# Two attention stages of a fused two-layer kernel: groups interleaved, transposes, gate products and the first expert product placed anew

### Which function is being tuned?

```python
# linear attention: q_w, k_w, v_w, o_w = basis @ coeffs.T (1024 x 256)
scores = jnp.einsum('btc,bsc->bts', x @ q_w, x @ k_w) * decay_weights   # strictly causal
retrieved = jnp.einsum('bts,bsc->btc', scores, x @ v_w)
out = jnp.einsum('btc,vc->btv', retrieved, o_w) * out_scale
# expert-weighted attention, then experts
n1 = _layernorm(x, ln1_w, ln1_b)
rw = _gating(n1.reshape(b * t, c), smha_sim, smha_gates, MIN_ATT).reshape(b, t, -1)
q = jnp.einsum('btc,ech,bte->bth', n1, q_proj, rw)      # k and v alike
attn = jnp.einsum('bts,bsh->bth', jax.nn.softmax(scores, axis=-1), v)   # causal
attn_out = jnp.einsum('bth,ehc,bte->btc', attn, o_proj, rw)
hs = x + attn_out
n2 = _layernorm(hs, ln2_w, ln2_b)
rw2 = _gating(n2.reshape(b * t, c), moe_sim, moe_gates, MIN_MOE).reshape(b, t, -1)
inter = jax.nn.gelu(jnp.einsum('btc,eci->btei', n2, w1), approximate=False)
moe_out = jnp.einsum('btei,eic,bte->btc', inter, w2, rw2)
```

### What was edited?

In the linear attention the n3 statistics, scale, transposes and basis products of the next group are placed inside the n1 phase of this group, on all engines. The n1 scale is computed for pairs of tiles and not for four. `ps_lo` and the n1 transposes get two buffers each, on banks used by other tiles before, and the projection units are dealt out anew. The residual update of a tile follows the statistics of the next. In the expert-weighted attention the n2 transposes get a tile of their own in place of `ps_T`, the gate product stands ahead of the asc transposes, the asc transposes ahead of the value product, and on VectorE asc is made ahead of the statistics of the new row. The four parts of the first expert product, with their Gelu, are placed in the last four steps of the pipeline.

```diff
-            ps_lo = ps(y, "ps_lo", [128, 1024], F32)
+        with ExitStack() as y:
+            ps_lo = [ps(y, "ps_lo%d" % k, [128, 1024], F32) for k in (1, 0)][::-1]
...
-        ps_om = ps(z, "ps_om", [128, 1024], F32)
         ps_ag = ps(z, "ps_ag", [128, 512], F32)
+        with ExitStack() as y:
+            ps_om = ps(y, "ps_om", [128, 1024], F32)
+        with ExitStack() as y:
+            ps_om0 = ps(y, "ps_om0", [128, 512], F32)
+            ps_n2m = ps(y, "ps_n2m", [128, 1024], BF16)
...
             n1_transposes(p0)
             n1_transposes(p0 + 1)
+            if s4 > 0:
+                proj_unit(k + 26)
+            n1_gate(p0)
+            n1_transposes(p0 + 2)
+            n1_gate(p0 + 1)
+            if s4 > 0:
+                proj_unit(k + 27)
+            n1_transposes(p0 + 3)
+            if s4 < 3:
+                n3_transposes(p0 + 4)
+                n3_transposes(p0 + 5)
+            if s4 > 0:
+                proj_unit(k + 28)
+            n1_gate(p0 + 2)
+            if s4 < 3:
+                p_matmuls(p0 + 4)
+                n3_transposes(p0 + 6)
             n1_gate(p0 + 3)
...
+        def l1_update(p):
+            i, u = 15 - p, p % 4
+            v.wait_ge(s_r4, p + 1)
+            v.scalar_tensor_tensor(xrow(i), ps_lo[u % 2][:], rO[:, p:p + 1], xrow(i), ALU.mult,
...
+                half_stats(ps_lo[u % 2], u)
                 v.bn_aggr(mvO[:, 2 * p:2 * p + 2], bst[:, 12 * u:12 * u + 12]).then_inc(s_m4, 1)
+                if u > 0:
+                    l1_update(p - 1)
...
+            l1_update(p0 + 3)
+            if s4 < 3:
+                for u in range(4):
+                    n3_stats(p0 + 4 + u)
+            if s4 > 0:
+                proj_add(k + 26)
+            gate_evict(p0, ps_ng, p0)
+            gate_evict(p0 + 1, ps_ng, p0 + 1)
+            if s4 > 0:
+                proj_add(k + 27)
+            if s4 < 3:
+                n3_evict(p0 + 4)
+                n3_evict(p0 + 5)
+            if s4 > 0:
+                proj_add(k + 28)
+            gate_evict(p0 + 2, ps_ng, p0 + 2)
+            if s4 < 3:
+                n3_evict(p0 + 6)
             gate_evict(p0 + 3, ps_ng, p0 + 3)
+            if s4 > 0:
+                proj_add(k + 29)
+            if s4 < 3:
+                n3_evict(p0 + 7)
             gating(0, s4, rw1_tm)
+            if s4 > 0:
+                proj_add(k + 30)
+                proj_add(k + 31)
...
             if bg == 0:
                 t.wait_ge(s_ex, i + 1)
-                if i >= 4:
-                    t.wait_ge(s_e7, i - 3)
-                elif i >= 2:
-                    t.wait_ge(s_ate, i - 1)
+                t.wait_ge(s_ate, max(i - 1, 0))
...
+            elif i >= 2:
+                t.wait_ge(s_e7, i - 1)
             for e in range(8):
                 ins = t.matmul(ps_om[:, half * 512:(half + 1) * 512], afm[i % 2][:, e * 128:(e + 1) * 128],
...
             i = it - 4
             if 0 <= i < NT:
                 t.wait_ge(s_ap7, i + 1)
-                t.wait_ge(s_ate, min(it - 1, NT))
-                if it >= 5:
-                    t.wait_ge(s_e7, it - 4)
+                t.wait_ge(s_hs, min(it - 2, NT))
                 for c in range(ND):
-                    ins = t.transpose(ps_T[:, c * 128:(c + 1) * 128], tmh[i % 2][:, c * 128:(c + 1) * 128], idbf[:])
+                    ins = t.transpose(ps_n2m[:, c * 128:(c + 1) * 128], tmh[i % 2][:, c * 128:(c + 1) * 128], idbf[:])
                 ins.then_inc(s_t7, 1)
+            if it > NT:
+                moe_inner_part(0, it - NT - 1)
...
+                l1_rstd(p0 + u)
+                if u >= 2:
+                    n1_rstd(2 * s4 + u - 2)
+            if s4 < 3:
+                n3_rstd(s4 + 1)
```

More of the change, by code:

```diff
@@ L238, in build @@
             ps_t = [ps(y, "ps_t%d" % k, [128, 1024], BF16) for k in range(2)]
+            ps_n1 = [ps(y, "ps_n1%d" % k, [128, 1024], BF16) for k in range(2)]
         with ExitStack() as y:
             ps_dh = [ps(y, "ps_dh%d" % k, [128, 512], F32) for k in range(2)]
-            ps_lo = ps(y, "ps_lo", [128, 1024], F32)
+        with ExitStack() as y:
+            ps_lo = [ps(y, "ps_lo%d" % k, [128, 1024], F32) for k in (1, 0)][::-1]
             ps_pj = [ps(y, "ps_pj%d" % k, [128, 384], F32) for k in range(2)]
@@ L363, in top4, with mean2, var2 @@
         return bass.AP(tl, 32 * base + k, [[128, 128], [8, 4], [0, e]])
+    def mean2(tl, j):
+        return bass.AP(tl, 4 * j, [[32, 128], [2, 2]])
+    def var2(tl, j):
+        return bass.AP(tl, 4 * j + 1, [[32, 128], [2, 2]])
     def mean4(tl, base):
@@ L683, in n1_gate @@
                          0, ps_ng)
-        for s4 in range(5):
+        n3_transposes(0)
+        n3_transposes(1)
+        p_matmuls(0)
+        n3_transposes(2)
+        p_matmuls(1)
+        n3_transposes(3)
+        p_matmuls(2)
+        p_matmuls(3)
+        for s4 in range(4):
             k = 32 * (s4 - 1)
             p0 = 4 * s4
[L688 to L699, removed]
+            if s4 > 0:
+                proj_unit(k)
+                proj_unit(k + 1)
             for u in range(4):
@@ L776, in tensor_program @@
                 t.wait_ge(s_re, p + 1)
-                if p > 0:
-                    t.wait_ge(s_x3, p)
+                if u == 0:
+                    t.wait_ge(s_e5, p0)
+                elif u == 1:
+                    t.wait_ge(s_hu, min(p0 + 4, 15))
+                else:
+                    t.wait_ge(s_x3, p - 1)
                 for half in range(2):
                     for c in range(2):
-                        ins = t.matmul(ps_lo[:, half * 512:(half + 1) * 512], rfm[u][:, c * 128:(c + 1) * 128],
+                        ins = t.matmul(ps_lo[u % 2][:, half * 512:(half + 1) * 512], rfm[u][:, c * 128:(c + 1) * 128],
                                        Zb[:, c * 1024 + half * 512:c * 1024 + (half + 1) * 512],
@@ L785, in tensor_program @@
                 if s4 > 0:
-                    proj_unit(k + 20 + 2 * u)
-                    proj_unit(k + 21 + 2 * u)
+                    proj_unit(k + 18 + 2 * u)
+                    proj_unit(k + 19 + 2 * u)
             n1_transposes(p0)
             n1_transposes(p0 + 1)
[L790 to L796, removed]
-            n1_gate(p0 + 3)
+            if s4 > 0:
[15 more added lines that the diff above has]
+                n3_transposes(p0 + 6)
+            n1_gate(p0 + 3)
+            if s4 > 0:
+                proj_unit(k + 29)
+            if s4 < 3:
+                p_matmuls(p0 + 5)
+                n3_transposes(p0 + 7)
+                p_matmuls(p0 + 6)
+            if s4 > 0:
+                proj_unit(k + 30)
+            if s4 < 3:
+                p_matmuls(p0 + 7)
+            if s4 > 0:
+                proj_unit(k + 31)
+        for x in range(32):
+            proj_unit(96 + x)
         qk_transposes(15)
@@ L830, in o_proj, with moe_inner_part, moe_inner @@
             ins.then_inc(s_om, 1)
+        def moe_inner_part(n, ipr):
+            e, g_ = n // 4, n % 4
+            o = (e % 2) * 8192
+            k = 4 * n + ipr
+            if k % 16 == 0:
+                t.wait_ge(s_mw1[e % 2], 16 * (e // 2 + 1))
+            if k >= 2:
+                t.wait_ge(s_mg, k - 1)
+            for half in range(2):
+                ic = 2 * ipr + half
+                for cc in range(ND):
+                    ins = t.matmul(ps_i5[ipr % 2][:, half * 512:(half + 1) * 512],
+                                   w1b[:, o + cc * 1024 + ic * 128:o + cc * 1024 + (ic + 1) * 128],
+                                   act_fm[:, cc * T + g_ * 512:cc * T + (g_ + 1) * 512],
+                                   start=(cc == 0), stop=(cc == ND - 1))
+            ins.then_inc(s_mi, 1)
+        def moe_inner(n):
+            for ipr in range(4):
+                moe_inner_part(n, ipr)
         t.wait_ge(s_qke, 16)
@@ L855, in tensor_program @@
                 o_proj(it - 3, 1)
+            i = it - 5
+            if 0 <= i < NT:
+                t.wait_ge(s_e7, i + 1)
+                t.wait_ge(s_nge, 16 + i)
+                t.wait_ge(s_asc, min(it - 1, NT))
+                gate_matmuls(16 + i, n2_tok(i), 1, ps_ag[:, 128:264])
+            i = it - 2
+            if 0 <= i < NT:
+                t.wait_ge(s_asc, i + 1)
+                t.wait_ge(s_pte, cgrp[min(it, NT)])
+                for e in range(8):
+                    ins = t.transpose(ps_T[:, e * 128:(e + 1) * 128], asc[i % 2][:, e * 128:(e + 1) * 128], idbf[:])
+                ins.then_inc(s_att, 1)
+            i = it - 1
             if 0 <= i < NT:
                 t.wait_ge(s_pte, cgrp[i + 1])
[L858 to L861, removed]
+                t.wait_ge(s_asc, i)
+                if i >= 4:
+                    t.wait_ge(s_nge, 16 + i - 3)
                 for j in range(i + 1):
@@ L1123, in vector_program @@
         x2_make(12)
+        n3_evict(2)
         x2_make(13)
+        n3_evict(3)
         y_stats(14)
         y_stats(15)
[L1127 to L1128 removed]
         def proj_add(k):
```

(128 more changed lines are left out.)

75 lines of the change are left out of this document (17 added, 58 removed).

### Where does the old version spend its time?

The page is one execution under the profiler, slowest core; times in us unless marked ns, Lnnn a source line. Parts: engine busy times, 40 slices in busy tenths (PEclk is TensorE's granted clock), DMA queues, the critical chain, the costliest instruction groups (busy, mean ns, idle before and its releaser), DMA issues.

```text
span 2587.0 us, 34071 instructions; the slowest of 8 cores (2569.9 to 2587.0 us)
## 1 busy us (share of the span) xinstructions
PE 2160.3 (84%) x11840; PEld 1079.2 (42%) x11840; DVE 1148.2 (44%) x1888; ACT 736.2 (28%) x1093; POOL 304.5 (12%) x636
## 2 busy tenths in 40 slices
PE   3998895999999953658578566699999999999996
PEld 2444453444444422434345233344444444444442
DVE  5443865566666683455454445311221221221245
ACT  3454763333233212221311344411111111111122
POOL 3100532000000333111110000100000000000023
PEclk8998997999999985778789678799999999999998
DMA  6655765222222734000000500123121121311024
GB/s 160 101 108 128 250 219 158 70 67 82 66 77 71 95 105 69 1 33 17 17 34 1 98 1 1 20 47 65 26 40 33 33 46 21 65 33 33 33 82 147
DMA packets 98597, 177.92 MB, mean 69 GB/s; under 512 B 31728, under 2 KB 46080, under 8 KB 98432
## 3 DMA queue, kind: packets, MB, share of 16 engines
q0 software_dynamic: 64512, 66.68, 15.4%
q1 hardware_dynamic: 33920, 109.06, 13.2%
HBM read 199.88 MB, written 25.17 MB: 87 GB/s over the span
## 4 chain that ended last, share of the span: by engine, by line
PE 74%; DVE 10%; ACT 4%; issue 4%; DMA 3%; POOL 3%; DVEq 0%; POOLq 0%; ACTq 0%; SPq 0%
PE ps_m L921 15%; PE ps_i5a L903 9%; PE ps_h L563 8%; PE ps_i5b L903 8%; PE ps_y L585 8%; PE ps_qkv L406 7%; PE ps_pj L610 7%; DVE bst L942 4%; PE ps_om L827 3%; PE ps_o L484 2%; PE ps_s L466 1%; ACT q_fm L1553 1%; PE ps_w L519 1%; ACT n1b L1488 1%; DMA bq_pp<-L_attn_b_qkv 1%
## 5 line engine op out<-in xcount | busy, mean ns | idle before, releaser
L1319 DVE SCALAR_TENSOR_TENSOR X<-ps_m,rw_tm,X 128x512 f32<-128x512 f32 x256 | 190.9, 750 | 663.9 <-PE ps_m L921 663.9
L921 PE MATMUL ps_m<-w2b,hm 128*128 128x512 bf16 x2048 | 447.6, 379 | 2.1 <-DVE X L1319 2.1
L921 PEld LDWEIGHTS ps_m<-w2b,hm 128*128 128x128 bf16 x2048 | 200.0, 98 | 244.6 <-issue 3.5
L585 PE MATMUL ps_y<-w2c,hf 128*128 128x512 bf16 x1024 | 231.1, 383 | 21.8 <-DVE X L1109 21.8
L903 PE MATMUL ps_i5a<-q_fm,w1b 128*128 128x512 bf16 x1024 | 238.1, 387 | 7.6 <-ACT hm L1571 7.6
L563 PE MATMUL ps_h<-q_fm,w1c 128*128 128x512 bf16 x1024 | 233.7, 381 | 0.0
L903 PE MATMUL ps_i5b<-q_fm,w1b 128*128 128x512 bf16 x1024 | 231.5, 379 | 0.0
L1571 ACT ACTIVATE hm<-ps_i5a 128x1024 bf16<-128x1024 f32 x64 | 65.6, 1024 | 541.1 <-PE ps_i5a L903 541.0
L1109 DVE TENSOR_TENSOR X<-X,ps_y 128x512 f32<-128x512 f32 x224 | 152.5, 686 | 126.7 <-PE ps_y L585 126.4
L610 PE MATMUL ps_pj<-wqkv,n1b 128*128 128x384 bf16 x1024 | 197.3, 347 | 4.8 <-DVE acc L1140 4.8
L406 PE MATMUL ps_qkv<-n_fm,wbuf 128*128 128x512 bf16 x768 | 178.4, 389 | 9.6 <-DVE n_fm L959 9.6
(11 more groups left out here) (303 smaller groups left out, 2301.6 us busy)
## 6 DMA issues: line engine op xcount, KB each, us to landing
wabs<-L_ffn_W SPq DMA_DIRECT2D x64, 512.0 KB, 6.5
tw<-L_ffn_W SPq DMA_DIRECT2D x64, 512.0 KB, 3.7
w1b<-L_ffn_w POOLq DMA_DIRECT2D x8, 2048.0 KB, 14.0
w2b<-L_ffn_w POOLq DMA_DIRECT2D x8, 2048.0 KB, 13.9
xs<-L_attn_x SPq DMA_DIRECT2D x8, 1024.0 KB, 9.6
xin<-L_attn_x POOLq DMA_DIRECT2D x16, 512.0 KB, 9.0
x_sc<-xin POOLq DMA_DIRECT2D x16, 512.0 KB, 6.5
xr<-x_sc SPq DMA_DIRECT2D x16, 512.0 KB, 3.9
```

The costliest lines, as they stand in the source:

```text
L585: ins = t.matmul(ps_y[k % 3][:], hf[n % 2][:, ic * 512 + u * 128:ic * 512 + (u + 1) * 128], w2c[c % 2][:, ic * 1024 + half * 512:ic * 1024 ...
L921: ins = t.matmul(ps_m5[k % 4][:], hm[n % 2][:, ic * 512 + u * 128:ic * 512 + (u + 1) * 128], w2b[:, o + ic * 1024 + half * 512:o + ic * 10 ...
L1319: v.scalar_tensor_tensor(dd, ps_m5[k % 4][:], rw2_tm[:, i * 8 + e:i * 8 + e + 1], dd, ALU.mult, ALU.add).then_inc(s_mev, 1)
```

### How long did it take before?

| what | before |
|---|---|
| time, median of 3 | 2586.94 us |
| the profiled execution's own time | 2589.51 us |
| its span, slowest core | 2587.0 us |
| TensorE busy | 2160.3 us (84%) |
| VectorE busy | 1148.2 us (44%) |
| ScalarE busy | 736.2 us (28%) |
| GpSimd busy | 304.5 us (12%) |
| mean granted TensorE clock, slowest core | 0.914 |

### What was expected?

Both stretches were taken as bounded by TensorE waiting on short chains of other engines, not throughput. 75 + 15 (linear attention) + 36 + 16 (attention) = 142 us off 2586.94 gave 2445 us, between 2395 and 2510.

### What happened to the run time?

Run time went down by 4.4%.

| what | before | after |
|---|---|---|
| time, median | 2586.73 us | 2472.6 us |
| profiled execution's own time | 2589.51 us | 2471.61 us |
| span, slowest core | 2587.0 us | 2469.8 us |
| mean granted TensorE clock, slowest core | 0.914 | 0.943 |
| last feed-forward product to first score product | 471.2 us | 418.5 us |

The ratio of the times is 0.9557, 95% interval 0.9538 to 0.9576. Some executions ran at a lower clock on one die or both; the ratios and the times of the experiments leave them out, the two medians of this table do not.

The account below looks back on a forecast made before the run.

Parts of the forecast that it names:

- Two output tiles and the scale by pairs: Linear attention: a second ps_lo buffer and n1 scaling by pairs take 25 us each off waits of 33.5 and 52.6 us.
- The interleave of groups: Linear attention: next group's statistics and transposes behind this group's n1 work take 45 us off 50.5 us of layer-norm waits.
- new stalls: Linear attention: 20 us charged against the 95 us of waits counted off, leaving 75 us.
- The attention's waits: Expert-weighted attention: steps fall from about 15 to 12 us, 36 us over 12 steps; filling the last three gives 11 us.
- The fill: Last three attention steps: waits of 3.96, 3.89 and 3.54 us filled by the first expert product, 11 us off.
- The way to the other side: VectorE holding ps_pj, 30 us a group, and o_proj's bank wait, 2 us a step: about 2610 us; slower: chance 0.01.
- The clock: Denser TensorE work raises the granted clock: some 15 us back in the linear attention, 5 us in the expert-weighted attention.
- the boundary wait: Linear attention: TensorE waits 50.5 us for the layer norm ahead of a group, at three boundaries; 45 us forecast off.

### Why was the prediction right, and where its terms were not?

The forecast was 2445 us, a range of 2395 to 2510, for a measured 2472.6. Direction and range held; the gain was 114 us where 142 were added up.

**The main cause.** TensorE stood waiting in both stages on short chains through the other engines; the change took a good part of those waits away, and the granted clock rose where they went. The two parts of the change are independent: alone, that of the linear attention gave 2534.0 us and that of the expert-weighted attention 2528.5 us, where the whole change gave 2472.6 and the kernel before 2586.7. Each shortened its own stretch (471.2 to 411.6 us, and 277.2 to 218.2 us) and left the other within 0.2 us. In these two kernels, with all matmul records present, TensorE's idle time fell by 51.0 and 32.2 us and its busy time, for the same products, by 8.6 and 26.8 us.

A stretch differs by up to 11 us between the cores of one execution. By the medians of the eight cores the two stretches fell by 57 us (471.2 to 413.9) and 54 us (271.5 to 217.4); the numbers of the slowest core of each kernel are 53 and 60.

**Two output tiles and the scale by pairs: right in the main.** I had put 50 us on these, 25 on each. With two output tiles, tiles of their own for the n1 transposes and the scale by pairs, and the groups not interleaved, the stretch fell by 41 us, of which 29 were idle time and 12 busy time. The wait for the output tile went from 33.5 to 10.6 us, nearly the 25 forecast; that for the scaled n1 tile from 52.6 to 38.6 us, 14 in place of 25. The waits for the projection buffers rose meanwhile from 4.8 to 12.6 us.

**The interleave of groups: the step that failed.** The prediction took 45 us off the 50.5 us waited at group boundaries and charged 20 us of new stalls. The boundary waits did not go, they were cut small: 26.3 us in twelve pieces remain, so 24 us came off. New ones came to about 25 us: 16.9 us for projection buffers, where 4.8 were waited before, 13.4 us for the n1 eviction (1.3 before), and 5.5 us for VectorE's copy of q and k out of PSUM, less 4.5 us for the gate evictions before; 8 of these 25 came already with the output tiles alone. So the interleave brought 16 us by the medians (429.9 to 413.9), where 45 less 20 had been forecast. I had counted only VectorE's side of it. In the merged phase the next group's scaling (1.3 us a tile) queues on ScalarE behind the n1 evictions (eight instructions, 2.9 us a tile), and TensorE has just six projection units to fill the time. With the eight eviction instructions of a tile made one, which leaves out that layer norm's weight and bias, the stretch fell by a further 16 us, to 398.1 us.

**The attention's waits: right in kind, too large in size.** I forecast 3 us off each of twelve steps and 11 us from filling the last three, 47 us. TensorE's idle time in the stretch fell by 32.2 us. The two causes named were the right ones: the shared transpose tile, and asc, the weighted attention result, standing behind the statistics in VectorE's list. A transpose tile of its own, with all orders kept, took 16 us off the stretch and left 38.9 us of waiting for asc, which the new orders then removed (another 34 us in all). An ordinary step did lose its 3 us, 13.93 to 10.52. But one thing was missed: once in four steps the gating of four tiles stands on VectorE ahead of the next maximum and the copy of the transposed probabilities, PT. With its wait for GpSimd it takes 7 us, where the prediction gave VectorE 9 us of work in every step. Before, it lay in part under the other waits, and TensorE waited 2.52 and 3.04 us for PT there; now, with the other waits gone, it stands out with 9.11 and 9.43 us, and these steps grew, from 17.66 and 18.52 to 18.70 and 19.99 us. The waits for PT rose from 5.6 to 30.1 us in all. Beside them the gate product placed ahead of the value product, both in one tile, costs 1.1 us for its eviction in each of twelve steps, 12.9 us, which the prediction did not have.

The fill gave 4 to 6 us, not 11. The prediction took its 11 us from three waits of the kernel before; with the new orders and no fill only two were left, 6.9 us, and the fill brought two short ones of its own (1.7 us for its Gelu, 1.8 for the next scaled tile). The wait of 4.9 us for the updated row X in the last steps stands with and without it.

**The way to the other side.** The prediction named two things that could make the kernel slower: the projection buffers held by VectorE, at 30 us a group, and the second half of the output product waiting for the n2 tile in its bank, at 2 us a step. Both exist and are small: 16.9 us for the buffers in the whole stretch, and 3.7 us in five waits for the bank. With the old orders the bank cost 10.9 us.

**The clock: the term that made good much of this.** I gave it 15 us in the linear attention and 5 us in the other. The kernels with one part alone show 8.6 us (291.2 to 282.6 us busy, granted clock 0.77 to 0.85) and 26.8 us (175.4 to 148.7 us busy, 0.78 to 0.89). That it is the clock shows in single instructions: the output products took 473 ns each on the mean before and 410 after. The Trainium skill, in "TensorE: Matmul & The Clock Gate", Part 1, says that a gate sets the engine's clock by how busy it has been recently. This trace agrees in the attention: where the waits went, the same products ran at 0.89 in place of 0.78. That the attention was not sped up by the stretch ahead of it shows in the kernel with the attention's part alone: the clock ahead was 0.77 as before, and in the attention 0.89.

**The sum by terms.** Linear attention: 90 us forecast (75 of waits, 15 of clock), 57 measured by the medians. Attention: 52 forecast (47 and 5), 54 measured, but made of 32 us of waits and 27 of clock on the slowest core. That the attention's total came out is luck: the waits gave 15 us less than forecast, the clock 22 more. Of the 28 us that the whole gain fell short of the sum, the largest single error is the boundary wait, 45 us forecast off it and 24 measured.

**Open.** The three parts of the kernel with two output tiles were not tried one by one, nor the attention's new orders without the tile. Why the attention stretch of the kernel before lies anywhere from 266.7 to 277.2 us on its eight cores is not known. That the linear stretch is 411.6 us on the slowest core of one kernel and 418.5 on that of another with the same linear code is within the spread of the cores: the medians are 414.4 and 413.9.

### What carries over to other kernels?

Before putting one phase inside another, add up each engine's serial work in the merged phase, ScalarE's and GpSimd's too, and ask what TensorE is left to do meanwhile: a wait cut into pieces is not a wait removed. A second output tile, by contrast, gave nearly what its wait promised. Work that comes once in four steps (here gating) can hide under waits that the change removes, so look at that step by itself. Where the granted clock is low in a stretch of many short waits, count the clock as a term of its own: here it was nearly half of one stretch's gain and about a sixth of the other's. And compare a stretch over all cores, not on the slowest of each kernel alone: here that changed differences of 16 us into 11 and 21.

### What did the runs show of the hardware?

The share of the clock was not expected at this size: in the attention 26.8 of 59.0 us came from the granted clock rising from 0.78 to 0.89, with 32.2 us of idle time taken out. In the linear attention 51.0 us of idle time came with only 8.6 us from the clock (0.77 to 0.85). So the clock's return is not in proportion to the idle time removed.

Two pairs of steps, by the medians of the eight cores, show it more sharply (on two cores of each kernel some 7 to 19 matmul records of a stretch are missing, too few to matter here). In the attention the own transpose tile took 13.9 us of idle time out and 3.6 us of busy time (granted clock 0.79 to 0.81), and the new orders a further 14.0 us of idle time but 19.6 us of busy time (0.81 to 0.88). In the linear attention the output tiles and pairs took out 29.4 us of idle and 12.4 us of busy time (0.77 to 0.81); the interleave took out 19 us more of idle time, and the mean granted clock rose to 0.84, yet the busy time rose from 278.2 to 282.1 us: the projection products took 337 ns each without it and 341 ns with it, on the slowest core of each kernel. So a higher mean granted clock over a stretch is not by itself less busy time. What decides between these cases is not shown here. Where the gain was large, the ordinary steps had come to a clock of 1.00, with 3.2 us idle in 10.5, from 0.87, with 5.0 idle in 13.9.
